# A graph kernel with another attention step: batches of 16 slots, softmax by scans, and a new order of VectorE's work

### What is the reference?

```python
def _gat_layer(x, src, dst, W, b, a, Wr):           # 3 layers, H=2 heads of F=64
    xl = (x @ W + b).reshape(-1, H, F)
    s = leaky_relu(xl[dst] + xl[src], 0.2)
    logits = einsum('ehf,hf->eh', s, a)
    m = segment_max(logits, dst)
    ex = exp(logits - m[dst])
    alpha = ex / segment_sum(ex, dst)[dst]
    out = segment_sum(xl[src] * alpha[:, :, None], dst)
    return elu(out + (x @ Wr)[:, None, :]).mean(axis=1)

x = layernorm(x + gat3(x))
# relations: h = x[src]; m = sum over r of (etypes == r) * (h @ weight[r])
x = layernorm(x + segment_sum(m, dst))
```

### What was edited?

Slots no longer come in pairs of one window, and there are 1664 of them, in 416 groups. The row of the destination's window is loaded for each slot from the table in DRAM by SyncE, four loads of 64 KB a group, instead of lying in SBUF as three bf16 parts. The maximum is now one for each destination node: logits of 16 slots lie on 32 partitions (two heads), and VectorE finds the maxima over each run of equal destinations with a scan forward and one back, a carry between slots, and masks that are made once. The accumulator is scaled once for each batch of 16 slots. The messages of a group all come from VectorE in one instruction, where ScalarE made three slots of four. In each step VectorE takes the messages of a group eight steps old first, then the leaky step of the new group. Buffers for gathered rows and one-hots hold 16 groups, in the relations too.

```diff
 GROUP = 4
-SLOTS = 1760
-UNIT = 2
-UNITS = SLOTS // UNIT
-LOG_UNIT = (UNIT * P).bit_length() - 1
-GROUPS = SLOTS // GROUP
-SLOT_COLS = -(-SLOTS // P)
-LOG_LANE = (SLOTS - 1).bit_length()
-REC = 4
+SLOTS = 1664
+SLOT_COLS = SLOTS // P
+STEPS = SLOTS // GROUP
+BATCH = 16
+BATCHES = SLOTS // BATCH
+MASK = 3 * P + 2
+CHAIN = 2 * HEADS * (BATCH + 1) + 2 * HEADS * BATCH
...
+            nc.vector.tensor_tensor(mask[:, :, 1:P], node[:, :, 1:P], node[:, :, 0:P - 1], ALU.is_equal).then_inc(masked, 1)
+            nc.vector.tensor_tensor(mask[:, :, P + 1:2 * P + 1], node[:, :, :], node[:, :, 0:1].to_broadcast(wide), ALU.is_equal).then_inc(masked, 1)
+            nc.vector.tensor_tensor(mask[:, :, 2 * P + 1:3 * P + 1], node[:, :, :], node[:, :, P - 1:P].to_broadcast(wide), ALU.is_equal).then_inc(masked, 1)
...
+    RING = 16
+    PER = BATCH // GROUP
+    BODIES = STEPS // RING
+    LOGITS, ROWS_AT, CHAIN_AT, REST_AT, MESSAGE, ADD = 1, 5, 6, 7, 8, 9
...
+                def load_windows(n, i, fresh):
+
+                    q = i % 4
+                    ws = windows(mybir.EngineType.SP, n * (RING * GROUP) + i * GROUP, GROUP)
                     if not fresh:
-                        sp.wait_ge(z_ready, l * STEPS + first + (i - (BODY - 1)))
-                    sp.dma_start(rec[:, i, :, :].rearrange("p s r -> p (s r)"),
-                                 lanes_of(recs)[:, bass.ds(first * (GROUP * REC) + i * (GROUP * REC), GROUP * REC)]
-                                 ).then_inc(rec_loaded[i], 16)
-
-                for i in range(BODY):
-                    load(0, i, True)
-                with sp.Fori(1, STEPS // BODY) as n:
-                    for i in range(BODY):
-                        load(n * BODY, i, False)
+                        sp.wait_ge(z_ready, l * STEPS + n * RING + (i - 3))
+                        sp.sem_inc(k["begun"], 1)
+                    for s in range(GROUP):
+                        sp.dma_start(xlw[:, q * GROUP + s, :], table[bass.ds(ws[s] * P, P), :]).then_inc(xlw_loaded[q], 16)
+
+                def load_masks(n, i, fresh):
+
+                    b, at = i // PER, i // PER % 2
+                    if not fresh:
+                        sp.wait_ge(below_done, l * BATCHES + n * (RING // PER) + (b - 1))
+                        sp.wait_ge(fall_done, l * BATCHES + n * (RING // PER) + (b - 1))
+                        sp.sem_inc(k["begun"], 1)
+                    for hd in range(HEADS):
+                        sp.dma_start(mask[hd * BATCH:hd * BATCH + BATCH, at, :],
+                                     d["masks"][bass.ds(n * (RING * GROUP) + b * BATCH, BATCH), :]).then_inc(mask_loaded[at], 16)
+                    sp.dma_start(link[0:1, at, :], d["chains"][bass.ds(n * (RING // PER) + b, 1), :]).then_inc(mask_loaded[at], 16)
+
...
-                def gather(first, i, fresh):
+                def gather(n, i, fresh):
 
                     if not fresh:
-                        pool.wait_ge(msg_ready, l * STEPS + first + (i - (BODY - 2)))
-                        pool.wait_ge(msg_ready2, l * STEPS + first + (i - (BODY - 2)))
-                    for j in (i, i + 1):
-                        pool.wait_ge(rec_loaded[j], l * (16 * (STEPS // BODY)) + (first * (16 // BODY) + 16))
-
-                    pool.sem_inc(gather_begun, 1)
-                    for j in (i, i + 1):
-                        for s in range(GROUP):
-                            nc.gpsimd.indirect_dma_start(
-                                xs[:, j * GROUP + s, :], None, table,
-                                bass.IndirectOffsetOnAxis(ap=rec[:, j, s, 0:1], axis=0)).then_inc(gathered[j], 16)
-
-                for i in range(0, BODY, 2):
+                        pool.wait_ge(msg_ready, l * STEPS + n * RING + (i - (RING - 1)))
+                    if i % 4 == 0:
+                        pool.wait_ge(idx_loaded[i // 4], l * (BODIES * 16) + n * 16 + 16)
+                    pool.sem_inc(k["begun"], 1)
+                    for s in range(GROUP):
+                        nc.gpsimd.indirect_dma_start(
+                            xs[:, i * GROUP + s, :], None, table,
+                            bass.IndirectOffsetOnAxis(ap=idx[:, i * GROUP + s:i * GROUP + s + 1], axis=0)).then_inc(gathered[i], 16)
...
+                        if later(n, i, 2):
+
+                            pe.wait_ge(zl_ready, g - 1)
                         z = ps_z[i % 2]
                         for s in range(GROUP):
                             nc.tensor.matmul(z[:, s * P:s * P + P], xs[:, i * GROUP + s, :], k["ident"][:, :], start=(s == 0), stop=False,
                                              is_transpose=True, **ONE)
-                        for u in range(2):
-                            w = values["w"][i % 2 * 2 + u]
-                            for part in range(3):
-                                last = nc.tensor.matmul(z[:, u * 2 * P:(u + 1) * 2 * P], xls[:, bass.ds(w * (3 * HF) + part * HF, HF)],
-                                                        hotT[:, i % 4, u * 2 * P:(u + 1) * 2 * P],
-                                                        start=False, stop=(part == 2), **ONE)
+                        for s in range(GROUP):
+                            last = nc.tensor.matmul(z[:, s * P:s * P + P], xlw[:, i % 4 * GROUP + s, :], hotT[:, i % 2, s * P:s * P + P],
+                                                    start=False, stop=True, **ONE)
                         last.then_inc(z_ready, 1)
...
+                            slot = j % PER * GROUP + s
+                            last = nc.tensor.matmul(ps_l[at], slide[:, BATCH - 1 - slot:3 * BATCH - 1 - slot], zl[:, j % 2, s * P:s * P + P],
+                                                    start=(slot == 0), stop=(slot == BATCH - 1), **ONE)
+                        last.then_inc(logits_ready, 1)
...
+                    if i % PER == CHAIN_AT % PER and stage(n, i, CHAIN_AT):
+
+                        b = l * BATCHES + batch_of(n, i - CHAIN_AT)
+                        first = (i - CHAIN_AT) % RING * GROUP
+                        pe.wait_ge(sides_done, b + 1)
+                        pe.sem_inc(k["begun"], 1)
+                        for side in range(2):
+                            nc.tensor.transpose(ps_cols[(i - CHAIN_AT) // PER % 2][:, side:side + 1], sides[:, side, :, :].rearrange("p h s -> p (h s)"), k["ident"][0:1, 0:1])
+                        pe.wait_ge(fall_done, b + 1)
+                        if later(n, i, CHAIN_AT + PER):
+                            pe.wait_ge(w_ready, b)
+                            pe.wait_ge(exp_done, b)
+                        nc.tensor.matmul(ps_fall, hot[0:1, first, :], fall[:, :], start=True, stop=True, **ONE).then_inc(cols_ready, 1)
+                    if i % PER == REST_AT % PER and stage(n, i, REST_AT):
+
+                        b = l * BATCHES + batch_of(n, i - REST_AT)
+                        pe.wait_ge(below_done, b + 1)
+                        pe.wait_ge(shrink_ready, b + 1)
+                        pe.sem_inc(k["begun"], 1)
+                        rows = HEADS * BATCH
+                        nc.tensor.transpose(ps_w, below[:, :], k["ident"][0:rows, 0:rows]).then_inc(w_ready, 1)
+                    if stage(n, i, MESSAGE):
+
+                        j = (i - MESSAGE) % RING
+                        pe.wait_ge(msg_ready, g - (MESSAGE - 1))
+                        for s in range(GROUP):
+                            if s % 2 == 0 and later(n, i, MESSAGE + 1):
+
+                                pe.wait_ge(acc_done, (g - MESSAGE - 1) * GROUP + (s + 2))
+                            last = nc.tensor.matmul(ps_s[s // 2][:, s % 2, :, :], hot[:, j * GROUP + s, :], msg[:, j % 2, s, :, :],
+                                                    start=True, stop=True, **ONE)
...
+                        a = acc[:, bass.ds(ws[s] * (HEADS * (D + 1)), HEADS * (D + 1))]
+                        nc.vector.tensor_tensor(a, a, ps_s[s // 2][:, s % 2, :, :].rearrange("p h f -> p (h f)"), ALU.add).then_inc(acc_done, 1)
...
+                        nc.vector.tensor_tensor(msg[:, j % 2, :, :, 0:D], xs[:, j * GROUP:j * GROUP + GROUP, :].rearrange("p s (h f) -> p s h f", h=HEADS),
+                                                msg[:, j % 2, :, :, D:D + 1].to_broadcast([P, GROUP, HEADS, D]), ALU.mult).then_inc(msg_ready, 1)
...
+                    def scan_ahead():
+
+                        b = batch_of(n, i - ROWS_AT)
+                        at = (i - ROWS_AT) // PER % 2
+                        dve.wait_ge(mask_loaded[at], l * (BATCHES * 24) + n * (RING // PER * 24) + ((i - ROWS_AT) // PER // 2 * 48 + 48))
+                        dve.wait_ge(logits_ready, l * STEPS + n * RING + (i - ROWS_AT) + PER)
+                        if later(n, i, ROWS_AT + PER):
+                            dve.wait_ge(rows_ready, l * BATCHES + b)
```

(239 more changed lines are left out.)

692 lines of the change are left out of this document (360 added, 332 removed).

### What did one profiled run look like?

The page is one execution under the profiler, slowest core; times in us unless marked ns, Lnnn a source line. Parts: engine busy times, 40 slices in busy tenths (PEclk is TensorE's granted clock), DMA queues, the critical chain, the costliest instruction groups (busy, mean ns, idle before and its releaser), DMA issues. The chain is left out here.

```text
span 10094.1 us, 230796 instructions
## 1 busy us (share of the span) xinstructions
PE 7613.1 (75%) x57684; PEld 6217.2 (62%) x57685; DVE 6541.7 (65%) x21964; ACT 4780.6 (47%) x15313; POOL 6825.2 (68%) x7080
## 2 busy tenths in 40 slices
PE   5889888888688988888588899888836444444443
PEld 2677777776377777777457777777733333333332
DVE  4788888887688888888768888888873222222223
ACT  1666666666366666666446666666622000000000
POOL 1777777776177777777437777777723777777775
PEclk5999999999599999999869999999977555555555
DMA  2222222224122222222312222222235111111114
GB/s 77 54 54 54 54 54 54 54 54 45 37 54 54 54 54 54 54 54 54 31 51 54 54 54 54 54 54 54 54 32 216 27 27 27 27 27 27 27 27 31
DMA packets 585005, 511.12 MB, mean 51 GB/s; under 512 B 411554, under 2 KB 459149, under 8 KB 584798
## 3 DMA queue, kind: packets, MB, share of 16 engines
q0 software_dynamic: 226272, 406.06, 20.5%
q1 hardware_dynamic: 342890, 99.33, 4.1%
q10 hardware_dynamic: 15764, 4.80, 0.2%
HBM read 430.45 MB, written 79.16 MB: 50 GB/s over the span
## 5 line engine op out<-in xcount | busy, mean ns | idle before, releaser
L694 POOL DMA_INDIRECT xs<-table,rec_in x5280 | 5025.2, 952 | 2243.8 <-issue 1567.8
L1258 POOL DMA_INDIRECT rows<-rel_table,rec_r x1760 | 1770.4, 1006 | 699.1 <-issue 531.1
L1343 PE MATMUL bank<-rows,hot_r 128*128 128x64 f32 x3520 | 1140.1, 444 | 1196.5 <-DMA rows<-rel_table,rec_r 624.7
L884 ACT ACTIVATE msg<-xs,msg 128x64 f32<-128x64 f32 x7920 | 2019.0, 338 | 0.0
L1029 DVE SCALAR_TENSOR_TENSOR acc<-acc,corr,bank 128x65 f32 x5280 | 1335.6, 277 | 827.6 <-issue 697.0
L987 DVE TENSOR_REDUCE tmax<-bank 128x2 f32<-128x512 f32 x2640 | 1804.7, 684 | 1.1 <-issue 1.1
L1343 PEld LDWEIGHTS bank<-rows,hot_r 128*128 128x128 f32 x3520 | 868.2, 313 | 1469.1 <-DVE acc L1389 646.8
L873 ACT ACTIVATE zl<-bank 128x512 f32<-128x512 f32 x1320 | 788.3, 597 | 1815.9 <-PE bank L764 1797.2
L795 PE MATMUL bank<-msg,hot_e 128*128 128x130 f32 x10560 | 1482.6, 283 | 10.9 <-DVE acc L1029 10.9
L806 PE MATMUL bank<-a,zl 128*128 128x128 f32 x10560 | 1392.7, 275 | 0.0
L1389 DVE TENSOR_TENSOR acc<-acc,bank 128x64 f32 x880 | 194.7, 221 | 1819.8 <-PE bank L1343 1819.8
(11 more groups left out here) (164 smaller groups left out, 8436.2 us busy)
## 6 DMA issues: line engine op xcount, KB each, us to landing
xs<-table,rec_in POOLq DMA_INDIRECT x5280
rel_table<-xls SPq DMA_DIRECT2D x98, 512.0 KB, 3.1
rows<-rel_table,rec_r POOLq DMA_INDIRECT x1760, 2.5
rec_in<-recs SPq DMA_DIRECT2D x1320, 8.0 KB
table<-zl SPq DMA_DIRECT2D x147, 128.0 KB, 1.8
rec_r<-recs SPq DMA_DIRECT2D x440, 8.0 KB, 1.8
recs<-blank SPq DMA_DIRECT2D x1, 3520.0 KB, 9.7
h<-in_x ACTq DMA_DIRECT2D x3, 800.0 KB
```

Source lines behind the costliest of these rows:

```text
L694: nc.gpsimd.indirect_dma_start(xs[:, j * GROUP + s, :], None, table, bass.IndirectOffsetOnAxis(ap=rec[:, j, s, 0:1], axis=0)).then_inc(gat ...
L884: last = nc.scalar.activation(msg[:, j % 2, s, hd, 0:D], xs[:, j * GROUP + s, hd * D:(hd + 1) * D], ACT.Copy, scale=msg[:, j % 2, s, hd, D ...
L1258: nc.gpsimd.indirect_dma_start(rows[:, slot, :], None, rel_table, bass.IndirectOffsetOnAxis(ap=rec[:, i, s, 2:3], axis=0)).then_inc(gather ...
L1343: nc.tensor.matmul(ps_s[i // 2 % 4], hot[:, i // 4, i % 4, :], rows[:, i % 8, :], start=(i % 2 == 0), stop=(i % 2 == 1)).then_inc(s_ready, 1)
```

### What were the times without the change?

| | before |
|---|---|
| time, median of three | 10112.48 us |
| profiled execution | 10095.86 us, span 10094.1 us |
| mean granted clock of TensorE | 0.838 |
| PE busy | 7613.1 us (75%) |
| VectorE busy | 6541.7 us (65%) |
| ScalarE busy | 4780.6 us (47%) |
| GpSimd busy | 6825.2 us (68%) |
| stretch 7700 to 10060 us, relations | POOL 1770.36 us busy, PE 1140.38, granted clock 0.50 |

### Did it help?

New time over old: 1.220, so slower.

The kernel takes 12335.24 us (12331.99 to 12337.4, four runs) against 10112.53 us of the kernel before (four runs too): a ratio of 1.220, 95% interval 1.218 to 1.222. It is 22% slower, where 9660 us was forecast.

The account below looks back on a forecast made before the run. GpSimd's gathers were taken to bound layers and relations: 10112 - 362 (layers) - 126 (relations) + 30 (longer pipeline drain and masks, less the bf16 split) = 9654 us; predicted 9660 us, range 9530 to 10100.

Parts of the forecast that it names:

- 96 slots less in each of four passes: Gathers on GpSimd: three layers lose 288 x 1.256 = 362 us, the relations lose 96 gathers, 126 us.
- 126 us less: Relation stage: 96 gathers fewer, bound by GpSimd at 1.308 us a gather, saving 126 us.
- 4.65 us a step: VectorE in a layer step: one-hot, leaky step, message, adds, register loads and short steps, just below the gathers.
- TensorE came out lighter: TensorE: six bf16 passes and two stages change to fp32 products of 0.275 us an instruction, lighter in all.
- the new step stays under 5.02 us: Layers: condition for 9654 us, that a new step takes less than GpSimd's four gathers, 5.02 us.
- The rival named beforehand: Layers: ring of PE sums, last add, next logits and SyncE window loads, 5.5 us a step, near 10250 us; slower given 0.24.

### Why was the prediction wrong?

**What held.** The forecast was 9660 us, from 96 slots less in each of four passes at 1.25 to 1.31 us a gather. The gathers bounded the kernel before, and the relation stage shows the gain alone: from first to last add it fell from 2326 to 2114 us, where 126 us less was forecast. VectorE's steps were not underestimated either: 4.65 us a step were added up for it, 0.52 us of this for register loads that don't count as busy, and it was busy 3.5 us of each step. TensorE came out lighter, as said, once nothing held it up: 4.3 us busy in a step, with ScalarE's copy moved, against 4.5 us before.

**The step that failed.** "That holds if the new step stays under 5.02 us", the time of four gathers, was judged by what each engine has to do in a step. The step's length was not set by any engine's load but by a ring through four queues, and it was 6.11 us in plain steps at full clock and 7.26 us on the mean. The layers went from 1320 steps of 5.05 us (6664 us) to 1248 of 7.26 us (9057 us): 2393 us more. This with 44 us more in the two gaps between the layers, less some 210 us in the relations, comes within 4 us of the measured 2223 us.

**The main cause.** ScalarE copies the weights of an old group into the message buffer (0.21 us, 128x8) only after the work of the new group: the scaled logit input and the transposed one-hots. In a plain step read from the trace the weights had been ready for 12.3 us and the buffer free for 9.3 us, but the copy stood in line behind the one-hots, these behind TensorE's logits, these behind TensorE's sums, these behind VectorE's adds, and these behind the messages that wait for the copy. So each message waited for the message before it plus a whole trip round. The Trainium skill, page "Trainium Architecture — The Big Picture", section "Inside one NeuronCore", says that each engine has its own instruction stream and meets the others only through semaphores. The trace agrees: the copy began right behind the instruction ahead of it on ScalarE, and not 9.3 us earlier, when its data and its buffer were there. With that copy alone (and, once in four steps, the exponentials of its batch) moved ahead of the new group's work the kernel took 9873 us instead of 12335, 2.2% less than before the change; the messages' wait of 353.9 us in a millisecond became 0.0, and the gathers were the bound again. This is shown, not argued.

**The order on VectorE.** Taking the old group's messages before the new group's leaky step puts the leaky step's 0.68 us into the ring. With these two swapped and ScalarE left alone, plain steps fell to 5.51 us and the kernel to 11712 us: 623 of the 2223 us lost. It hurts only as long as the message is late; with ScalarE's copy moved and VectorE's order kept, GpSimd waited 2.7 us in a millisecond for messages, and nothing more of it is left to see.

**The clock.** Between plain steps of 6.11 us and the mean of 7.26 us lie the two steps of each four in which TensorE stood about 2.5 us for VectorE's batch work behind the late message. After one such stop its granted clock was 0.50 (1.2 GHz) for the next 3.2 us, and eight sums took 2.10 us, where eight in a row took 1.16 us at a granted clock of 1.00. The Trainium skill, page "TensorE: Matmul & The Clock Gate", section "What's actually happening", names these two levels, 1.2 and 2.4 GHz; the rows show both, as 0.50 and 1.00. With the copy moved, the mean granted clock between 1000 and 2000 us went from 0.87 to 0.97. How much of the 1.15 us a step is clock and how much is waiting was not separated. Moving only VectorE's fall and logits below the peak ahead of the messages gave 440 us: TensorE's stop before the fall went from 82.8 us in a millisecond to nothing, but its wait for messages grew from 118.2 to 191.0 us.

**The rival named beforehand.** A ring in which TensorE's sums wait for the last add and the next logits behind them, with SyncE's window loads, was put at 5.5 us a step and near 10250 us. The kind was right and two links were in it, but ScalarE's was missed, and its 5.5 us were not worked out by following it once round. The window loads did not set the step: with all of them kept and ScalarE's copy moved, the gathers ran almost without a break, at 5.27 us a step.

**What was also off.** Even without the ring, 9660 us was some 200 us low. With ScalarE's copy and VectorE's fall and peak steps both moved ahead, the kernel took 9851 us. Each gather of the layers then took 1.014 us instead of 0.951, and 1.319 us with its issue instead of 1.256, which is 314 us over 4992 gathers. The relations gave a part of it back, 199 us less than before against the 126 us forecast.

### What carries over to other kernels?

In a pipeline over several engines, add up loads to find a floor, and then follow one group's dependences through every engine's queue once round: the ring counts each instruction that stands ahead in an in-order queue, also where it needs nothing from the other. If one engine takes the oldest group first, look at the order on the others: here an old group's small step behind a new group's work on ScalarE undid the order on VectorE. When every engine is partly idle and GpSimd's gathers wait for buffers, look for the shortest instruction that something long waits for.

### What did the hardware show beside?

A stop of TensorE of 2.43 us was followed by 3.2 us at half clock, while a plain step with stops of 1.45 and 0.44 us kept 1.00. Not every stop is alike: between 1000 and 2000 us of the changed kernel all 34 stops of 2.4 us before the fall were followed by half clock, but only 17 of the 34 stops of 2.7 us before the transpose of the logits below their peak.

Gathers do not cost the same everywhere. Their median is 0.944 us in every run, but between 1000 and 2000 us the mean was 0.949 us in the changed kernel and 0.944 us with only VectorE's fall and peak steps moved, and 1.014 to 1.035 us in the three variants with an earlier weight copy or leaky step; single ones took 1.4 to 1.7 us. The traffic alone does not make them long: with the fall and peak steps moved it was 79 GB/s, and with the leaky step moved 80 GB/s at 1.035 us a gather. Nor does one step of VectorE go with all of them. Between 1000 and 1600 us of the run with ScalarE's copy first, 55% of the gathers over 1.02 us lay beside a message on VectorE, and 24% of the others. Between 1000 and 2000 us of the run with the leaky step first it was 16% and 10%, while 86% of the long ones, and 4% of the others, lay beside VectorE's making of one-hots. The Trainium skill, page "DMA: Bandwidth & Descriptors", section "SWDGE vs HWDGE vs iDMA", says that GpSimd writes the descriptors of its DMAs into SBUF, and that VectorE locks it out of that memory while it works in what the page calls 2-port perf mode. No row shows in which mode VectorE's steps ran here, so what lengthens the gathers stays open.
